# A perceiver block in fp32: router logits from centred rows, with the bias row's share added behind the matmul

## The chip, the cores and the metric

One core of one Trainium2 chip. The metric is device time in microseconds for one launch; the kernel before took 193.56 us (median of 3 runs, 193.21 to 194.05).

## The reference

```python
x = x + xattn(layernorm(x), ctx)             # x 128x256, ctx 12544x256: softmax(ex @ eother.T) @ ctx
x = x + hyena(layernorm(x))                  # projection to 3*256, two long convolutions by FFT, gated
h = layernorm(layernorm(x)) * norm_g + norm_b
se = (layernorm(slot_embeds) * slot_g + slot_b) * scale       # 16 experts x 64 slots, 256 wide
logits = einsum('nd,esd->nes', h, se)                         # 128 x 1024
dispatch = softmax(logits, over n);  combine = softmax(logits, over all slots)
slots = einsum('nd,nes->esd', h, dispatch)
eout = (gelu(slots @ Wg + bg) * (slots @ Wu + bu)) @ Wd + bd  # 16 experts, hidden 512
x = x + combine @ eout
```

## The kernel before

Each engine has its own instruction stream, and semaphores order them. Attention walks the 12544 context rows in 25 groups of up to 512, software-pipelined over PE, ACT, DVE and POOL. Then come the two convolutions (as matmuls with tables), with the slot embeddings normalised by ACT, transposed by PE and copied out by ACT at their end. The router follows: the normalised x2 is transposed, multiplied by `norm_g` and `norm_b` where it leaves PSUM, and gives the logits in pieces of 1, 3 and 4 blocks of 128 slots. The first block's logits are made twice (transposed for the maximum over the rows, and plain with the maximum subtracted by a matmul), so that the first expert pair can start early. Eight expert pairs follow, with their weights streamed in by DMA.

Of the kernel before, what the change touches and what calls it, by code (L numbers as in the profile page):

```python
# [13 lines left out]
def perceiver_kernel(nc, x, ctx_in, xattn_W, proj_w, proj_b, filter_time, norm_g, norm_b,  # L14
# [3 lines left out]
    ALU = mybir.AluOpType  # L18
# [33 lines left out]
    with st:  # L52
# [97 lines left out]
        ones_sq = sb("ones_sq", [P, P], fp32, ffn)  # L150
        diag = sb("diag", [P, P], fp32, ffn)
# [4 lines left out]
        conv.close()  # L156
        gate = sb("gate", [P, 2, F], fp32, ffn)
# [27 lines left out]
        gs_rdy = sem("gs_rdy")  # L185
        shift_rdy, hidT2_rdy = sem("shift_rdy"), sem("hidT2_rdy")
# [12 lines left out]
        z_rdy, zT_ps, xn_rdy, xnT_rdy = sem("z_rdy"), sem("zT_ps"), sem("xn_rdy"), sem("xnT_rdy")  # L199
        L_ps, L_rdy, LT_ps, LT_rdy = sem("L_ps"), sem("L_rdy"), sem("LT_ps"), sem("LT_rdy")  # L200
# [3 lines left out]
        sq_set, diag_rdy, shift_ps, dsum_ps = sem("sq_set"), sem("diag_rdy"), sem("shift_ps"), sem("dsum_ps")  # L204
# [158 lines left out]
        L_BANK = (1, 4, 0)  # L363
        DISP_BANK = (None, 3, 0)
        SLOTS_AT = (((1, 0), (5, 0)), ((4, 0), (5, 0)), ((7, 0), (0, 0)))
        UP_BANK = (2, 0)
        SE_BANK = (6, 4, 2, 6)
# [7 lines left out]
        def _(pe):  # L375
            def keep_busy(n):

                for _ in range(n):
                    nc.tensor.transpose(bank[0][:, 0:P], ident, ident)
# [102 lines left out]
            pe.wait_ge(minus_set, 1)  # L482
            pe.wait_ge(bb_rdy, DK)
# [25 lines left out]
            keep_busy(1)  # L509
            transpose_xh(pe, 1)  # L510
            pe.wait_ge(ld_pw, 32)
# [16 lines left out]
            def transpose_slots(n):  # L528

                k, half = n // 2, n % 2  # L530
                pe.wait_ge(se_rdy, 4 * (half + 1))
                if n == 3:
                    pe.wait_ge(seT_rdy, 1)
                for j in range(4):
                    last = nc.tensor.transpose(bank[SE_BANK[n]][:, j * P:(j + 1) * P],
                                               se[:, 4 * half + j, k * P:(k + 1) * P], ident)
                last.then_inc(seT_ps, 1)

            project(D, 2 * D, 6)

            pe.wait_ge(spec_rdy, 2 * ORDER)
            for o in range(ORDER):
# [15 lines left out]
            for n in range(4):  # L558
                transpose_slots(n)
            keep_busy(6)  # L560
# [6 lines left out]
            keep_busy(4)  # L567
            pe.wait_ge(xnT_rdy, DK)
            pe.wait_ge(seT_rdy, 4)

            def logits(n, chunks=range(DK)):
                lo, hi = PIECES[n]
                for k in chunks:
                    last = nc.tensor.matmul(bank[L_BANK[n]][:, 0:(hi - lo) * P], xnT[:, k, :],  # L574
                                            seT[:, k, lo * P:hi * P], start=(k == 0), stop=(k == DK - 1))
                if k == DK - 1:
                    last.then_inc(L_ps, 1)

            def transposed_logits():

                for k in range(DK):
                    last = nc.tensor.matmul(bank[LT_BANK[0]][:, 0:P], seT[:, k, 0:P], xnT[:, k, :],
                                            start=(k == 0), stop=(k == DK - 1))
                last.then_inc(LT_ps, 1)

            def first_logits():
                for k in range(DK):
                    nc.tensor.matmul(bank[3][:, 0:P], xnT[:, k, :], seT[:, k, 0:P], start=(k == 0), stop=False)

            def shift_logits():  # L590

                pe.wait_ge(sq_set, 1)
                pe.wait_ge(diag_rdy, 1)
                nc.tensor.matmul(bank[3][:, 0:P], ones_sq[:, :], diag[:, :], start=False, stop=True
                                 ).then_inc(shift_ps, 1)

            def dispatch_sums():

                nc.tensor.matmul(bank[2][:, 0:1], disp[:, 0:P], ones_sq[:, 0:1], start=True, stop=True
                                 ).then_inc(dsum_ps, 1)  # L600

            def first_logits_back():
                pe.wait_ge(LT_rdy, 1)
                nc.tensor.transpose(bank[L_BANK[0]][:, 0:P], dT[:, 0, :], ident).then_inc(L_ps, 1)

            def transpose_logits(n):
                lo, hi = PIECES[n]
                pe.wait_ge(L_rdy, n if n == 1 else len(PIECES))
# [5 lines left out]
            def transpose_dispatch(n):  # L614
                lo, hi = PIECES[n]
                pe.wait_ge(dexp_rdy, n)
# [118 lines left out]
            for p in range(PAIRS + 1):  # L735
# [44 lines left out]
        def _(act):  # L780
# [81 lines left out]
            prob_hi(None, 0, GT * P)  # L862
            exps(None, 1, GT * P)
# [8 lines left out]
            spectrum(0)  # L872
# [4 lines left out]
            act.wait_ge(shift_rdy, 1)  # L877
            for j in range(PAIRS):
                nc.scalar.activation(se[:, j, :], se[:, j, :], ACT.Identity, scale=se_rstd[:, j:j + 1],
                                     bias=se_shift[:, j:j + 1]).then_inc(se_rdy, 1)  # L880
            act.wait_ge(gs_rdy, 1)

            for n in range(4):
                act.wait_ge(seT_ps, n + 1)
                k, half = n // 2, n % 2
# [4 lines left out]
            act.wait_ge(zT_ps, 1)  # L890
            k = 1
            nc.scalar.activation(xnT[:, k, :], bank[1][:, k * P:(k + 1) * P], ACT.Identity,
                                 scale=col[:, 3, k:k + 1], bias=col[:, 4, k:k + 1]).then_inc(xnT_rdy, 1)

            act.wait_ge(xn_rdy, 1)
            nc.scalar.activation(xn_hi[:, :], xn[:, :], ACT.Copy).then_inc(xnhi_rdy, 1)

            def dispatch_hi(n):
                lo, hi = PIECES[n]
                act.wait_ge(disp_ps, n)  # L900
# [3 lines left out]
            def copy_logits(done, n):  # L904
                lo, hi = PIECES[n]
                act.wait_ge(L_ps, done + 1)
                nc.scalar.activation(comb[:, lo * P:hi * P], bank[L_BANK[n]][:, 0:(hi - lo) * P], ACT.Copy
                                     ).then_inc(L_rdy, 1)

            def exp_dispatch(n):  # L910

                lo, hi = PIECES[n]
                act.wait_ge(cmax_rdy, n)
# [13 lines left out]

            act.wait_ge(diag_rdy, 1)
            nc.scalar.activation(dT[:, 0, :], bank[LT_BANK[0]][:, 0:P], ACT.Copy).then_inc(LT_rdy, 1)
            act.wait_ge(shift_ps, 1)  # L930
            nc.scalar.activation(disp[:, 0:P], bank[3][:, 0:P], ACT.Exp).then_inc(disp_rdy, 1)
            copy_logits(0, 1)
            copy_slots(0)
            exp_dispatch(1)

            def combine_copy(half):
                act.wait_ge(combT_ps, half + 1)
                act.wait_ge(disp_ps, 2)
# [3 lines left out]
            for p in range(PAIRS):  # L942
                act.wait_ge(gate_rdy, p + 1)
                nc.scalar.activation(gate[:, p % 2, :], gate[:, p % 2, :], ACT.Gelu).then_inc(gelu_rdy, 1)
                if p == 0:
                    copy_logits(1, 2)
                    dispatch_hi(1)
                    copy_logits(2, 0)
# [32 lines left out]
        def _(pool):  # L981
            nc.gpsimd.memset(neg_half[:, :], -0.5).then_inc(const_set, 1)
            nc.gpsimd.memset(zero[:, :], 0.0).then_inc(const_set, 1)
            nc.gpsimd.memset(ones_sq[:, :], 1.0).then_inc(sq_set, 1)
# [28 lines left out]
            power(1, rstd[:, 0:1], mv[:, 1:2], 1)  # L1013
            power(2, se_rstd[:, :], se_mv[:, :, 1], PAIRS)
# [4 lines left out]
        def _(dve):  # L1019
# [26 lines left out]
            nc.vector.memset(negm[:, RING - 1:RING], BIG)  # L1046
            nc.vector.memset(c_hi[:, :, :, D:D + 2].bitcast(fp32), 1.0).then_inc(one_set, 1)
# [316 lines left out]
```

## Time and profile before

| what | value |
|---|---|
| time, median of 3 | 193.56 us |
| profiled execution: its time, its span | 193.79 us, 191.7 us |
| PE busy | 186.6 us (97%) |
| DVE, ACT, POOL busy | 125.7, 108.8, 82.3 us |
| granted PE clock | 1.00 |
| chain that ended last: PE, ACT, DMA, DVE | 93%, 2%, 2%, 1% |

The span is the traced part of one execution. The chain that ended last is followed backwards from the last instruction, at each step to what released it; its shares say which engine set the end.

### The profile page before, as it was taken

Reading aid. Unit: us, or ns where it says so; the run is one execution under the profiler, and the core shown is the slowest. Engines: PE = TensorE matmul, PEld = TensorE weight load, DVE = VectorE, ACT = ScalarE, POOL = GpSimd, SP = SyncE. Lnnn points to the kernel's source line nnn. Section 1 sums busy time; section 2 is a strip of 40 time slices with the busy share of each in tenths; the row PEclk is TensorE's granted clock in tenths of the full one; section 3 lists DMA queues with packets and bytes.
Section 4 is the critical chain, followed back from the end, with each engine's and each line's share of the span. In section 5 each row is a group of like instructions: output and inputs, shape, how many; then the busy total and the mean of one; then the engine's idle time right before and its main releaser. Section 6 shows DMA issues by size and latency. Waiting matters only on the chain.

```text
span 191.7 us, 3968 instructions
## 1 busy us (share of the span) xinstructions
PE 186.6 (97%) x1268; PEld 146.1 (76%) x1268; DVE 125.7 (66%) x272; ACT 108.8 (57%) x226; POOL 82.3 (43%) x61
## 2 busy tenths in 40 slices
PE   6999999999999999999999999999999999999995
PEld 4888999999999989999999989874544645454463
DVE  3376997798778779777778788743663513515542
ACT  3458768776777776776775542967358521113110
POOL 2678879868778767877868013100000000000000
DMA  5999958756775774974494299999999999993300
GB/s 185 322 350 343 335 161 267 260 178 219 235 244 161 270 263 145 326 229 165 140 231 113 96 357 372 355 370 369 379 364 385 286 344 293 284 213 88 87 0 27
DMA packets 25051, 47.01 MB, mean 245 GB/s; under 512 B 1616, under 2 KB 12112, under 8 KB 25040
## 3 DMA queue, kind: packets, MB, share of 16 engines
q1 hardware_dynamic: 23808, 43.52, 68.7%
q10 hardware_dynamic: 1232, 3.35, 7.4%
q8 instruction: 6, 0.10, 0.2%
q14 instruction: 5, 0.04, 0.1%
HBM read 46.73 MB, written 0.13 MB: 244 GB/s over the span
## 4 chain that ended last, share of the span: by engine, by line
PE 93%; ACT 2%; DMA 2%; DVE 1%; issue 0%; SPq 0%; ACTq 0%
PE bank L668 15%; PE bank L413 11%; PE bank L682 6%; PE bank L454 6%; PE bank L458 6%; PE bank L456 6%; PE bank L426 6%; PE bank L430 6%; PE bank L428 6%; PE bank L439 6%; PE bank L730 2%; PE bank L720 2%; PE bank L555 2%; DMA W_sb<-in_L_xattn_W_dram 2%; PE bank L574 2%; PE bank L388 2%
## 5 line engine op out<-in xcount | busy, mean ns | idle before, releaser
L1003 POOL TENSOR_TENSOR c_lo<-raw,c_hi 128x1024 fp32r<-128x1024 f32 (+1 forms) x25 | 54.0, 2158 | 21.0 <-ACT c_hi L799 21.0
L1081 DVE TENSOR_TENSOR cT_lo<-bank,cT_hi 128x512 fp32r<-128x512 f32 (+1 forms) x50 | 31.7, 675 | 9.7 <-ACT cT_hi L826 8.6
L826 ACT ACTIVATE cT_hi<-bank 128x512 fp32r<-128x512 f32 (+1 forms) x48 | 25.6, 584 | 9.8 <-PE bank L413 9.7
L454 PE MATMUL bank<-c_hi,pT_hi 128*128 128x258 f32 x98 | 29.9, 305 | 0.0
L458 PE MATMUL bank<-c_hi,pT_lo 128*128 128x258 f32 x98 | 27.7, 282 | 0.0
L456 PE MATMUL bank<-c_lo,pT_hi 128*128 128x256 f32 x98 | 27.5, 281 | 0.0
L998 POOL TENSOR_TENSOR c_hi<-raw,zero 128x512 fp32r<-128x512 f32 (+1 forms) x25 | 25.7, 1027 | 1.5 <-DMA raw<-in_ctx_dram 1.5
L413 PE MATMUL bank<-tab,raw 128*128 128x128 f32 x196 | 25.6, 273 | 0.2 <-DVE cT_lo L1081 0.2
L833 ACT ACTIVATE pT_hi<-bank 128x512 fp32r<-128x512 f32 (+1 forms) x25 | 14.7, 590 | 14.5 <-PE bank L439 14.5
L413 PEld LDWEIGHTS bank<-tab,raw 128*128 128x128 f32 x196 | 22.1, 141 | 0.8 <-issue 0.3
L426 PE MATMUL bank<-cT_hi,q_hi 128*128 128x512 f32 (+1 forms) x50 | 21.5, 430 | 0.0
L1099 DVE TENSOR_TENSOR pT_lo<-bank,pT_hi 128x512 fp32r<-128x512 f32 (+1 forms) x25 | 17.0, 679 | 5.2 <-ACT pT_hi L833 5.0
L1093 DVE TENSOR_SCALAR_CACHE_REDUCE nsc<-bank,s,negm 128x512 f32<-128x512 f32 (+1 forms) x25 | 19.8, 793 | 0.8 <-PE bank L430 0.7
L841 ACT ACTIVATE prob<-nsc,negm 128x512 f32<-128x512 f32 (+1 forms) x25 | 17.8, 710 | 3.3 <-DVE nsc L1093 2.9
L430 PE MATMUL bank<-cT_hi,q_lo 128*128 128x512 f32 (+1 forms) x50 | 19.5, 390 | 0.0
L428 PE MATMUL bank<-cT_lo,q_hi 128*128 128x512 f32 (+1 forms) x50 | 19.3, 386 | 0.0
L456 PEld LDWEIGHTS bank<-c_lo,pT_hi 128*128 128x128 f32 x98 | 18.7, 190 | 0.0
L454 PEld LDWEIGHTS bank<-c_hi,pT_hi 128*128 128x128 f32 x98 | 18.5, 189 | 0.0
L458 PEld LDWEIGHTS bank<-c_hi,pT_lo 128*128 128x128 f32 x98 | 18.5, 189 | 0.0
L799 ACT ACTIVATE c_hi<-raw 128x512 fp32r<-128x512 f32 (+1 forms) x25 | 15.6, 625 | 0.0
L668 PE MATMUL bank<-early_gu,slots_or_se 128*64 128x512 f32 x64 | 15.2, 600 | 0.0
L1109 DVE SCALAR_TENSOR_TENSOR O<-O,alpha,bank 128x258 f32<-128x258 f32 x25 | 12.1, 482 | 4.3 <-PE bank L458 2.9
(178 smaller groups left out, 291.4 us busy)
## 6 DMA issues: line engine op xcount, KB each, us to landing
raw<-in_ctx_dram SPq DMA_DIRECT2D x24, 512.0 KB, 3.8
bias<-biases_dram ACTq DMA_DIRECT2D x10, 320.0 KB, 7.5
late_gu<-in_L_ffn_Wg_dram SPq DMA_DIRECT2D x3, 1024.0 KB, 10.6
late_gu<-in_L_ffn_Wu_dram SPq DMA_DIRECT2D x3, 1024.0 KB, 11.2
late_d<-in_L_ffn_Wd_dram SPq DMA_DIRECT2D x3, 1024.0 KB, 13.7
early_gu<-in_L_ffn_Wg_dram SPq DMA_DIRECT2D x4, 512.0 KB, 4.8
early_gu<-in_L_ffn_Wu_dram SPq DMA_DIRECT2D x4, 512.0 KB, 4.8
early_d<-in_L_ffn_Wd_dram SPq DMA_DIRECT2D x4, 512.0 KB, 4.9
```

The lines of the kernel that those rows point to most:

```text
L413: last = nc.tensor.transpose(bank[h][:, t * P:(t + 1) * P], raw[:, slot, t, h * P:(h + 1) * P], ident)
L426: nc.tensor.matmul(bank[2 + r][:, 0:n], q_hi[:, h, :], cT_hi[:, r, h, 0:n], start=(h == 0), stop=False)
L428: nc.tensor.matmul(bank[2 + r][:, 0:n], q_hi[:, h, :], cT_lo[:, r, h, 0:n], start=False, stop=False)
L430: last = nc.tensor.matmul(bank[2 + r][:, 0:n], q_lo[:, h, :], cT_hi[:, r, h, 0:n], start=False, stop=(h == DK - 1))
L454: nc.tensor.matmul(bank[6 + r][:, 0:D + 2], ph, c_hi[:, slot, t, :], start=(t == 0), stop=False)
L456: nc.tensor.matmul(bank[6 + r][:, 0:D], ph, c_lo[:, slot, t, :], start=False, stop=False)
L458: last = nc.tensor.matmul(bank[6 + r][:, 0:D + 2], pl, c_hi[:, slot, t, :], start=False, stop=(t == nt - 1))
L668: last = nc.tensor.matmul(bank[b][a * SL:(a + 1) * SL, :], slotsT[:, k, p * P + a * SL:p * P + (a + 1) * SL], w_gu(s, which, a, a + 1)[:, ...
L826: nc.scalar.activation(cT_hi[:, g % 2, h, 0:n], bank[h][:, 0:n], ACT.Copy).then_inc(cThi_rdy, 1)
L998: nc.gpsimd.tensor_tensor(c_hi[:, slot, 0:nt // 2, 0:D], raw[:, slot, 0:nt // 2, :], zero[:, 0:1].unsqueeze(2).broadcast_to([P, nt // 2, D ...
L1003: nc.gpsimd.tensor_tensor(c_lo[:, slot, 0:nt, :], raw[:, slot, 0:nt, :], c_hi[:, slot, 0:nt, 0:D].bitcast(fp32), ALU.subtract).then_inc(cl ...
L1081: nc.vector.tensor_tensor(cT_lo[:, g % 2, h, 0:n], bank[h][:, 0:n], cT_hi[:, g % 2, h, 0:n].bitcast(fp32), ALU.subtract).then_inc(cTlo_rdy, 1)
```

## The change

x2 less its mean is transposed and goes into the logits' matmuls without waiting for the norm's rstd. `norm_g` moves into the slots' columns (`col`), and rstd and the share of `norm_b` (one number for each slot, `beta`) are put on when DVE takes the logits out of PSUM (`finish_logits`). The share needs the row slot_g * norm_b spread over all partitions: DVE makes a diagonal and PE two 128-column matmuls of it in the prologue; DVE takes the products with the raw slots in the attention loop; `beta` is transposed, written to DRAM by ACT's queue, and read back to all partitions (512 KB) behind ACT's copies of the spectra. The first block's logits now take the same path as the others, and its second product, the shift and the sums by matmul are gone. In the convolutions ACT and POOL take over the third projection's way out of PSUM and x1, and half of the slots' normalising and one of the four transposes move ahead.

```diff
@@ PE
+            pe.wait_ge(diag_rdy, DK)
+            for k in range(DK):
+                last = nc.tensor.matmul(bank[7][:, cols(k)], minus[:, :], diag[:, cols(k)], start=True, stop=True)
+            last.then_inc(brow_ps, 1)
...
+                if i == GROUPS:
+                    pe.wait_ge(beta_rdy, 1)
+                    nc.tensor.transpose(bank[3][0:PAIRS, 0:P], beta[:, :], ident).then_inc(betaT_ps, 1)
...
-            keep_busy(1)
+            pe.wait_ge(betaT_rdy, 1)
             transpose_xh(pe, 1)
+            transpose_slots(0)
...
                 if o == 0:
+                    pe.wait_ge(seT_rdy, 1)
                     project(2 * D, 3 * D, 7)
...
-            pe.wait_ge(z_rdy, 1)
+            pe.wait_ge(xc_rdy, 1)
             for k in range(DK):
-                last = nc.tensor.transpose(bank[(7, 1)[k]][:, k * P:(k + 1) * P], xh[:, k * P:(k + 1) * P], ident)
-            last.then_inc(zT_ps, 1)
+                nc.tensor.transpose(bank[XC_BANK[k]][:, 0:P], x_sb[:, cols(k)], ident).then_inc(xcT_ps, 1)
...
-            transposed_logits()
-            first_logits()
+            pe.wait_ge(seT_rdy, 2)
+            for k in range(DK):
+                pe.wait_ge(xcT_rdy[k], 1)
+                logits(0, (k,))
             logits(1, (0,))
-            shift_logits()
+            pe.wait_ge(seT_rdy, 4)
+            transpose_logits(0)
             logits(1, (1,))
+            transpose_dispatch(0)
+            logits(2, (0,), 0)
             gather(0)
-            dispatch_sums()
             transpose_logits(1)
...
-                    logits(2)
-                    first_logits_back()
+                    logits(2, (1,), 0)
+                    logits(2, range(DK), 1)
                     transpose_dispatch(1)
@@ ACT
+            nc.scalar.activation(beta_j, bank[3][0:PAIRS, 0:P], ACT.Copy).then_inc(betaT_rdy, 1)
+            act.wait_ge(betaT_rdy, 1)
+            act.dma_start(share_dram.rearrange("(j p) -> j p", p=P), beta_j).then_inc(st_beta, 16)
+            normalise((0, 1, 2, 3))
...
+            spectrum(0)
             spectrum(1)
+            act.wait_ge(st_beta, 16)
+            act.dma_start(comb[:, :], share_dram.rearrange("(a n) -> a n", a=1).broadcast_to([P, SLOTS])
+                          ).then_inc(ld_beta, 16)
+            slots_evacuated(0)
...
+            exp_dispatch(0)
+            act.wait_ge(disp_ps, 1)
+            nc.scalar.activation(disp[:, 0:P], bank[DISP_BANK[0]][:, 0:P], ACT.Copy).then_inc(disp_rdy, 1)
@@ DVE
+            for k in range(DK):
+                nc.vector.tensor_scalar(diag[:, cols(k)], ident, col[:, 1, k:k + 1], col[:, 4, k:k + 1],
+                                        ALU.mult, ALU.mult).then_inc(diag_rdy, 1)
...
+                    if u < 2:
+                        slot_stats(n, 3 * u)
+                    else:
+                        slot_dot(n, 3 * (u - 2))
...
+            nc.vector.tensor_scalar(x_sb[:, :], x2[:, :], mv[:, 0:1], None, ALU.subtract).then_inc(xc_rdy, 1)
+            dve.wait_ge(xcT_ps, 1)
+            nc.vector.tensor_copy(xnT[:, 0, :], bank[XC_BANK[0]][:, 0:P]).then_inc(xcT_rdy[0], 1)
             dve.wait_ge(rstd_rdy, 4)
...
+            def finish_logits(n):
+                lo, hi = PIECES[n]
+                dve.wait_ge(L_ps, n + 1)
+                dve.wait_ge(ld_beta, 16)
+                nc.vector.scalar_tensor_tensor(out=comb[:, lo * P:hi * P], in0=bank[L_BANK[n]][:, 0:(hi - lo) * P],
+                                               scalar=rstd[:, 0:1], in1=comb[:, lo * P:hi * P],
+                                               op0=ALU.mult, op1=ALU.add).then_inc(L_rdy, 1)
...
+            finish_logits(0)
+            dve.wait_ge(ld_row, 32)
+            dve.wait_ge(z_rdy, 1)
+            link(nc.vector.tensor_tensor(xn[:, :], xh[:, :], g_row[:, 0, :], ALU.mult))
+            dispatch_max(0).then_inc(cmax_rdy, 1)
```

## Rows read from the trace of the kernel before

**Rows 1.** The chain that ended last, prologue to router: start us, us, what.

```profile
10.81 0.34 PE bank L485 x4
...
126.99 0.45 PE bank L588 x4
...
131.95 1.91 PE bank L574 x4
133.86 0.11 PE bank L604
```

**Rows 2.** The timeline of the router: start us, us, engine, line, operation, idle before.

```profile
124.72 0.41 DVE L1216 TENSOR_SCALAR xh<-x,mv,rstd 128x256 f32<-128x256 f32 x1 [0.66 <-POOL rstd L989]
...
128.79 0.61 PE L631 MATMUL bank<-disp,xn 128*128 128x128 f32 x4
...
130.01 1.94 PE L668 MATMUL bank<-early_gu,slots_or_se 128*64 128x512 f32 x8
```

**Rows 3.** DMA issues, whole span: KB each, median us from issue to landing.

```profile
bias<-biases_dram ACTq DMA_DIRECT2D x10, 320.0 KB, 7.5
```

More of the change, by code:

```diff
@@ L149, in perceiver_kernel @@
         rs = sb("rs", [P, 4], fp32, ffn)
-        ones_sq = sb("ones_sq", [P, P], fp32, ffn)
-        diag = sb("diag", [P, P], fp32, ffn)
+        bdot = sb("bdot", [P, PAIRS], fp32, ffn)
+        beta = sb("beta", [P, PAIRS], fp32, ffn)
+        b_neg = sb("b_neg", [P, 1], fp32, ffn)
         conv = ExitStack()
@@ L156, in perceiver_kernel @@
         conv.close()
+        b_row, junk = p_sb[:, 0:D], p_sb[:, D:2 * D]
+        diag, beta_j = p_sb[:, 2 * D:3 * D], p_sb[0:PAIRS, 2 * D + P:3 * D]
+        share_dram = nc.dram_tensor("share_dram", (SLOTS,), fp32, kind="Internal").ap()
         gate = sb("gate", [P, 2, F], fp32, ffn)
@@ L185, in perceiver_kernel @@
         gs_rdy = sem("gs_rdy")
+        diag_rdy, brow_ps, brow_rdy = sem("diag_rdy"), sem("brow_ps"), sem("brow_rdy")
+        betaT_ps, betaT_rdy = sem("betaT_ps"), sem("betaT_rdy")
+        bdot_rdy, beta_rdy, st_beta, ld_beta = sem("bdot_rdy"), sem("beta_rdy"), sem("st_beta"), sem("ld_beta")
+        p2s_rdy, p2_rdy = sem("p2s_rdy"), sem("p2_rdy")
+        linv_rdy, x1_rdy = sem("linv_rdy"), sem("x1_rdy")
+        xc_rdy = sem("xc_rdy")
+        xcT_rdy = [sem(f"xcT_rdy{k}") for k in range(DK)]
         shift_rdy, hidT2_rdy = sem("shift_rdy"), sem("hidT2_rdy")
@@ L198, in perceiver_kernel @@
         prod_rdy, conv_ps = sem("prod_rdy"), sem("conv_ps")
-        z_rdy, zT_ps, xn_rdy, xnT_rdy = sem("z_rdy"), sem("zT_ps"), sem("xn_rdy"), sem("xnT_rdy")
-        L_ps, L_rdy, LT_ps, LT_rdy = sem("L_ps"), sem("L_rdy"), sem("LT_ps"), sem("LT_rdy")
+        z_rdy, xcT_ps, xn_rdy = sem("z_rdy"), sem("xcT_ps"), sem("xn_rdy")
+        L_ps, L_rdy, LT_ps = sem("L_ps"), sem("L_rdy"), sem("LT_ps")
         cmax_rdy, dexp_rdy = sem("cmax_rdy"), sem("dexp_rdy")
@@ L362, in perceiver_kernel @@
         LT_BANK = (6, 7, 1)
-        L_BANK = (1, 4, 0)
-        DISP_BANK = (None, 3, 0)
+        L_BANK = (3, 4, 0)
+        DISP_BANK = (2, 3, 0)
         SLOTS_AT = (((1, 0), (5, 0)), ((4, 0), (5, 0)), ((7, 0), (0, 0)))
         UP_BANK = (2, 0)
-        SE_BANK = (6, 4, 2, 6)
+        SE_BANK = (7, 2, 0, 6)
+        SE_PIECE = ((0, 0), (1, 0), (0, 1), (1, 1))
+        XC_BANK = (7, 1)
         V_BANK, FREQ_BANK, CONV_BANK = (2, 0), (4, 1), (5, 3)
@@ L375, in _, with keep_busy @@
         def _(pe):
-            def keep_busy(n):
+            def keep_busy(n, b=0):
                 for _ in range(n):
-                    nc.tensor.transpose(bank[0][:, 0:P], ident, ident)
+                    nc.tensor.transpose(bank[b][:, 0:P], ident, ident)
             pe.wait_ge(idle_set, 1)
@@ L498, in _ @@
             weigh(None, 0, 0, GT)
+            pe.wait_ge(brow_rdy, 1)
             with pe.Fori(0, LOOPS) as n:
@@ L508, in _, with transpose_slots @@
                 spectrum(o)
-            keep_busy(1)
+            pe.wait_ge(betaT_rdy, 1)
             transpose_xh(pe, 1)
+            def transpose_slots(n):
+                k, half = SE_PIECE[n]
+                pe.wait_ge(se_rdy, 4 * (half + 1))
+                for j in range(4):
+                    last = nc.tensor.transpose(bank[SE_BANK[n]][:, j * P:(j + 1) * P],
+                                               se[:, 4 * half + j, k * P:(k + 1) * P], ident)
+                last.then_inc(seT_ps, 1)
+            transpose_slots(0)
             pe.wait_ge(ld_pw, 32)
@@ L526, in project @@
                 last.then_inc(proj_ps, 1)
[L528 to L537, printed above, removed]
             project(D, 2 * D, 6)
-            pe.wait_ge(spec_rdy, 2 * ORDER)
+            pe.wait_ge(spec_rdy, 2)
             for o in range(ORDER):
@@ L549, in _ @@
                 if o == 0:
+                    pe.wait_ge(seT_rdy, 1)
                     project(2 * D, 3 * D, 7)
+                    pe.wait_ge(spec_rdy, 2 * ORDER)
                 for h in range(2):
@@ L557, in _ @@
                     last.then_inc(conv_ps, 1)
-            for n in range(4):
+            for n in range(1, 4):
                 transpose_slots(n)
-            keep_busy(6)
-            pe.wait_ge(z_rdy, 1)
+            keep_busy(2, 4)
+            pe.wait_ge(xc_rdy, 1)
             for k in range(DK):
-                last = nc.tensor.transpose(bank[(7, 1)[k]][:, k * P:(k + 1) * P], xh[:, k * P:(k + 1) * P], ident)
-            last.then_inc(zT_ps, 1)
-            keep_busy(4)
-            pe.wait_ge(xnT_rdy, DK)
@@ L569, in _, with logits @@
-            pe.wait_ge(seT_rdy, 4)
-            def logits(n, chunks=range(DK)):
+                nc.tensor.transpose(bank[XC_BANK[k]][:, 0:P], x_sb[:, cols(k)], ident).then_inc(xcT_ps, 1)
+            keep_busy(2, 4)
+            def logits(n, chunks=range(DK), part=None):
                 lo, hi = PIECES[n]
+                lo, hi = (lo * P, hi * P) if part is None else (lo * P + part * 2 * P, lo * P + (part + 1) * 2 * P)
+                at = lo - PIECES[n][0] * P
                 for k in chunks:
-                    last = nc.tensor.matmul(bank[L_BANK[n]][:, 0:(hi - lo) * P], xnT[:, k, :],
-                                            seT[:, k, lo * P:hi * P], start=(k == 0), stop=(k == DK - 1))
-                if k == DK - 1:
+                    last = nc.tensor.matmul(bank[L_BANK[n]][:, at:at + hi - lo], xnT[:, k, :],
+                                            seT[:, k, lo:hi], start=(k == 0), stop=(k == DK - 1))
+                if k == DK - 1 and part != 0:
@@ L577, in logits @@
                     last.then_inc(L_ps, 1)
[L579 to L604, printed above, removed]
@@ L606, in transpose_logits @@
             def transpose_logits(n):
                 lo, hi = PIECES[n]
-                pe.wait_ge(L_rdy, n if n == 1 else len(PIECES))
+                pe.wait_ge(L_rdy, n + 1)
                 for c in range(lo, hi):
@@ L615, in transpose_dispatch @@
                 lo, hi = PIECES[n]
-                pe.wait_ge(dexp_rdy, n)
+                pe.wait_ge(dexp_rdy, n + 1)
                 for c in range(lo, hi):
@@ L862, in _ @@
             prob_hi(None, 0, GT * P)
+            act.wait_ge(brow_ps, 1)
+            nc.scalar.activation(b_row, bank[7][:, 0:D], ACT.Copy).then_inc(brow_rdy, 1)
             exps(None, 1, GT * P)
@@ L870, in _, with normalise, slots_evacuated @@
                 step(None, i)
-            spectrum(0)
+            def normalise(tiles):
+                act.wait_ge(shift_rdy, 1)
+                for j in tiles:
+                    nc.scalar.activation(se[:, j, :], se[:, j, :], ACT.Identity, scale=se_rstd[:, j:j + 1],
+                                         bias=se_shift[:, j:j + 1]).then_inc(se_rdy, 1)
+            def slots_evacuated(n):
+                act.wait_ge(gs_rdy, 1)
+                act.wait_ge(seT_ps, n + 1)
+                k, half = SE_PIECE[n]
+                nc.scalar.activation(seT[:, k, half * 512:(half + 1) * 512], bank[SE_BANK[n]][:, :],
+                                     ACT.Identity, scale=col[:, 1, k:k + 1], bias=col[:, 2, k:k + 1]
+                                     ).then_inc(seT_rdy, 1)
+            act.wait_ge(betaT_ps, 1)
+            nc.scalar.activation(beta_j, bank[3][0:PAIRS, 0:P], ACT.Copy).then_inc(betaT_rdy, 1)
+            act.wait_ge(betaT_rdy, 1)
+            act.dma_start(share_dram.rearrange("(j p) -> j p", p=P), beta_j).then_inc(st_beta, 16)
+            normalise((0, 1, 2, 3))
             for k in range(DK):
@@ L875, in _ @@
                 nc.scalar.activation(xhT[:, k, :], bank[XH_BANK[1][k]][:, 0:P], ACT.Copy).then_inc(xhT_rdy, 1)
+            spectrum(0)
             spectrum(1)
[L877 to L885, printed above, removed]
-                nc.scalar.activation(seT[:, k, half * 512:(half + 1) * 512], bank[SE_BANK[n]][:, :],
-                                     ACT.Identity, scale=col[:, 1, k:k + 1], bias=col[:, 2, k:k + 1]
-                                     ).then_inc(seT_rdy, 1)
@@ L890, in _ @@
[L890 to L896, printed above, removed]
+            act.wait_ge(st_beta, 16)
+            act.dma_start(comb[:, :], share_dram.rearrange("(a n) -> a n", a=1).broadcast_to([P, SLOTS])
+                          ).then_inc(ld_beta, 16)
@@ new lines, in _ @@
+            slots_evacuated(0)
+            act.wait_ge(rstd_rdy, 3)
+            act.wait_ge(proj_ps, 4)
+            nc.scalar.activation(p_sb[:, 2 * D:3 * D], bank[7][:, 0:D], ACT.Identity, scale=rstd[:, 0:1]
+                                 ).then_inc(p2s_rdy, 1)
+            normalise((4, 5, 6, 7))
+            act.wait_ge(linv_rdy, 1)
+            nc.scalar.activation(x1[:, :], xn[:, :], ACT.Identity, scale=linv[:, 0:1]).then_inc(x1_rdy, 1)
+            slots_evacuated(1)
+            slots_evacuated(2)
@@ L898, in dispatch_hi @@
+            act.wait_ge(xcT_ps, 2)
+            nc.scalar.activation(xnT[:, 1, :], bank[XC_BANK[1]][:, 0:P], ACT.Copy).then_inc(xcT_rdy[1], 1)
+            slots_evacuated(3)
             def dispatch_hi(n):
                 lo, hi = PIECES[n]
-                act.wait_ge(disp_ps, n)
+                act.wait_ge(disp_ps, n + 1)
                 nc.scalar.activation(disp_hi[:, 0:(hi - lo) * P], bank[DISP_BANK[n]][:, 0:(hi - lo) * P], ACT.Copy
                                      ).then_inc(disphi_rdy, 1)
[L904 to L908, printed above, removed]
@@ L910, in exp_dispatch @@
             def exp_dispatch(n):
                 lo, hi = PIECES[n]
-                act.wait_ge(cmax_rdy, n)
+                act.wait_ge(cmax_rdy, n + 1)
                 for c in range(lo, hi):
@@ L925, in copy_slots @@
                                      ).then_inc(slots_rdy, 1)
[L928 to L932, printed above, removed]
+            exp_dispatch(0)
+            act.wait_ge(disp_ps, 1)
+            nc.scalar.activation(disp[:, 0:P], bank[DISP_BANK[0]][:, 0:P], ACT.Copy).then_inc(disp_rdy, 1)
             copy_slots(0)
+            act.wait_ge(xn_rdy, 1)
+            nc.scalar.activation(xn_hi[:, :], xn[:, :], ACT.Copy).then_inc(xnhi_rdy, 1)
             exp_dispatch(1)
@@ L937, in combine_copy @@
                 act.wait_ge(combT_ps, half + 1)
-                act.wait_ge(disp_ps, 2)
+                act.wait_ge(disp_ps, 3)
                 nc.scalar.activation(combT[:, 4 * half:4 * half + 4, :].rearrange("p j n -> p (j n)"),
@@ L945, in _ @@
                 if p == 0:
-                    copy_logits(1, 2)
                     dispatch_hi(1)
-                    copy_logits(2, 0)
                     copy_slots(1)
@@ L983, in _ @@
             nc.gpsimd.memset(zero[:, :], 0.0).then_inc(const_set, 1)
-            nc.gpsimd.memset(ones_sq[:, :], 1.0).then_inc(sq_set, 1)
             pool.wait_ge(const_set, 2)
@@ L1012, in _ @@
             split_ctx(None, LAST, LAST % RING, LAST_T)
-            power(1, rstd[:, 0:1], mv[:, 1:2], 1)
-            power(2, se_rstd[:, :], se_mv[:, :, 1], PAIRS)
+            power(1, se_rstd[:, :], se_mv[:, :, 1], PAIRS)
+            power(2, rstd[:, 0:1], mv[:, 1:2], 1)
+            pool.wait_ge(p2s_rdy, 1)
+            nc.gpsimd.tensor_tensor(p_sb[:, 2 * D:3 * D], p_sb[:, 2 * D:3 * D], pb[:, 2 * D:3 * D], ALU.add
+                                    ).then_inc(p2_rdy, 1)
             power(3, rstd[:, 0:1], mv[:, 1:2], 1)
@@ L1046, in _ @@
             nc.vector.memset(negm[:, RING - 1:RING], BIG)
+            nc.vector.memset(bdot[:, :], 0.0).then_inc(bdot_rdy, 1)
             nc.vector.memset(c_hi[:, :, :, D:D + 2].bitcast(fp32), 1.0).then_inc(one_set, 1)
@@ L1053, in _, with slot_dot, row_sum @@
             nc.vector.tensor_scalar(WW[:, 1, :], bank[7][:, 0:D + 1], -1.0, None, ALU.mult).then_inc(WW_rdy, 1)
+            dve.wait_ge(ld_ident, 16)
+            for k in range(DK):
+                nc.vector.tensor_scalar(diag[:, cols(k)], ident, col[:, 1, k:k + 1], col[:, 4, k:k + 1],
+                                        ALU.mult, ALU.mult).then_inc(diag_rdy, 1)
             def slot_stats(loop, j):
-                if loop is None:
-                    nc.vector.bn_stats(se_stat[:, j, :], se[:, j, :]).then_inc(stat_rdy, 1)
-                else:
-                    nc.vector.bn_stats(se_stat[:, bass.ds(loop + j, 1), :].rearrange("p j s -> p (j s)"),
-                                       se[:, bass.ds(loop + j, 1), :].rearrange("p j d -> p (j d)")
-                                       ).then_inc(stat_rdy, 1)
+                nc.vector.bn_stats(se_stat[:, bass.ds(loop + j, 1), :].rearrange("p j s -> p (j s)"),
+                                   se[:, bass.ds(loop + j, 1), :].rearrange("p j d -> p (j d)")
+                                   ).then_inc(stat_rdy, 1)
+            def slot_dot(loop, j):
+                dve.wait_ge(bdot_rdy, loop * 2 + (1 if j == 0 else 2))
+                nc.vector.scalar_tensor_tensor(out=junk, in0=se[:, bass.ds(loop + j, 1), :].rearrange("p j d -> p (j d)"),
+                                               scalar=1.0, in1=b_row, op0=ALU.mult, op1=ALU.mult,
+                                               accum_out=bdot[:, bass.ds(loop + j, 1)]).then_inc(bdot_rdy, 1)
+            def row_sum():
+                dve.wait_ge(bdot_rdy, 2 * LOOPS + 1)
+                nc.vector.tensor_scalar(junk, b_row, 1.0, 0.0, ALU.mult, ALU.add, accum_out=b_neg[:, 0:1]
+                                        ).then_inc(bdot_rdy, 1)
             def slot_variance():
-                dve.wait_ge(stat_rdy, PAIRS)
+                dve.wait_ge(stat_rdy, 2 * LOOPS)
                 for j in range(PAIRS):
@@ L1072, in slot_shift @@
             def slot_shift():
-                dve.wait_ge(rstd_rdy, 3)
+                dve.wait_ge(rstd_rdy, 2)
                 nc.vector.scalar_tensor_tensor(out=se_shift, in0=se_mv[:, :, 0], scalar=-1.0, in1=se_rstd[:, :],
                                                op0=ALU.mult, op1=ALU.mult).then_inc(shift_rdy, 1)
+                dve.wait_ge(bdot_rdy, 2 * LOOPS + 2)
+                link(nc.vector.scalar_tensor_tensor(out=beta[:, :], in0=se_mv[:, :, 0], scalar=b_neg[:, 0:1],
+                                                    in1=bdot[:, :], op0=ALU.mult, op1=ALU.subtract))
+                nc.vector.scalar_tensor_tensor(out=beta[:, :], in0=beta[:, :], scalar=scale_b[:, 0:1],
+                                               in1=se_rstd[:, :], op0=ALU.mult, op1=ALU.mult).then_inc(beta_rdy, 1)
             def ctx_lo(loop, g, n):
@@ L1119, in step @@
                     running_max(loop, i, (GT if full else tiles_of(i)) * P)
+                if i == LAST:
+                    slot_shift()
                 if 1 <= i <= GROUPS:
@@ L1141, in _ @@
             dve.wait_ge(ld_scale, 16)
+            dve.wait_ge(diag_rdy, DK)
             for i in (1, 2):
-                last = nc.vector.tensor_scalar(col[:, i, :], col[:, i, :], scale_b[:, 0:1], None, ALU.mult)
+                last = nc.vector.scalar_tensor_tensor(out=col[:, i, :], in0=col[:, i, :], scalar=scale_b[:, 0:1],
+                                                      in1=col[:, 3, :], op0=ALU.mult, op1=ALU.mult)
             last.then_inc(gs_rdy, 1)
             dve.wait_ge(ld_se, 16)
+            dve.wait_ge(brow_rdy, 1)
             with dve.Fori(0, LOOPS) as n:
@@ L1148, in _ @@
                     step(n, FIRST + u)
-                    if u == 0:
-                        slot_stats(n, 0)
+                    if u < 2:
+                        slot_stats(n, 3 * u)
+                    else:
+                        slot_dot(n, 3 * (u - 2))
+            slot_variance()
+            row_sum()
             for i in range(FIRST + RING * LOOPS, GROUPS + 2):
                 step(None, i)
-                if i < FIRST + RING * LOOPS + PAIRS - LOOPS:
-                    slot_stats(None, i - FIRST - RING * LOOPS + LOOPS)
             update_output(None, LAST - 1)
@@ L1171, in _ @@
             nc.vector.tensor_tensor(mv[:, 1:2], mv[:, 1:2], l_eps, ALU.add).then_inc(var_rdy, 1)
-            slot_variance()
             def projected(dst, b, lo, n):
@@ L1178, in _ @@
             dve.wait_ge(ld_pw, 32)
-            dve.wait_ge(rstd_rdy, 2)
+            dve.wait_ge(rstd_rdy, 3)
             for h in range(2):
@@ L1182, in _ @@
                 projected(vbuf[:, 0, cols(h)], V_BANK[h], h * P, P).then_inc(v_rdy, 1)
-            dve.wait_ge(proj_ps, 3)
-            link(projected(p_sb[:, D:2 * D], 6, D, D))
             for o in range(ORDER):
@@ L1192, in _ @@
                 if o == 0:
-                    dve.wait_ge(proj_ps, 4)
-                    link(projected(p_sb[:, 2 * D:3 * D], 7, 2 * D, D))
-                    slot_shift()
+                    dve.wait_ge(proj_ps, 3)
+                    link(projected(p_sb[:, D:2 * D], 6, D, D))
                 for h in range(2):
@@ L1202, in _ @@
                         if h == 0:
-                            link(nc.vector.reciprocal(linv[:, :], total))
-                            link(nc.vector.tensor_scalar(x1[:, :], y[:, :], linv[:, 0:1], None, ALU.mult))
-                    else:
+                            nc.vector.reciprocal(linv[:, :], total).then_inc(linv_rdy, 1)
+                    else:
+                        dve.wait_ge(p2_rdy, 1)
+                        dve.wait_ge(x1_rdy, 1)
                         link(nc.vector.tensor_tensor(xn[:, cols(h)], bank[CONV_BANK[h]][:, 0:P],
@@ L1217, in _ @@
                                     ).then_inc(z_rdy, 1)
-            dve.wait_ge(ld_row, 32)
-            dve.wait_ge(z_rdy, 1)
-            dve.wait_ge(zT_ps, 1)
-            nc.vector.tensor_scalar(xnT[:, 0, :], bank[7][:, 0:P], col[:, 3, 0:1], col[:, 4, 0:1],
-                                    ALU.mult, ALU.add).then_inc(xnT_rdy, 1)
-            link(nc.vector.tensor_tensor(xn[:, :], xh[:, :], g_row[:, 0, :], ALU.mult))
-            nc.vector.tensor_tensor(xn[:, :], xn[:, :], g_row[:, 1, :], ALU.add).then_inc(xn_rdy, 1)
+            def finish_logits(n):
[5 more added lines that the diff above has]
+                                               op0=ALU.mult, op1=ALU.add).then_inc(L_rdy, 1)
             def dispatch_max(n):
@@ L1235, in inverse_sums @@
                 lo, hi = PIECES[n]
-                dve.wait_ge(dexp_rdy, n)
+                dve.wait_ge(dexp_rdy, n + 1)
                 link(nc.vector.reciprocal(cinv[:, lo:hi], csum[:, lo:hi]))
@@ L1252, in copy_slots @@
                                       ).then_inc(slots_rdy, 1)
-            link(dispatch_max(0))
-            nc.vector.tensor_scalar(diag[:, :], ident, cmax[:, 0:1], None, ALU.mult).then_inc(diag_rdy, 1)
+            finish_logits(0)
[3 more added lines that the diff above has]
+            dispatch_max(0).then_inc(cmax_rdy, 1)
+            nc.vector.tensor_tensor(xn[:, :], xn[:, :], g_row[:, 1, :], ALU.add).then_inc(xn_rdy, 1)
+            finish_logits(1)
             copy_slots(0)
-            dve.wait_ge(dsum_ps, 1)
-            link(nc.vector.reciprocal(cinv[:, 0:1], bank[2][:, 0:1]))
             dispatch_max(1).then_inc(cmax_rdy, 1)
@@ L1269, in _ @@
                         dve.wait_ge(hid_rdy, p - 1)
-                    if p in (1, 4):
-                        inverse_sums({1: 1, 4: 2}[p])
+                    if p in (0, 1, 4):
+                        inverse_sums({0: 0, 1: 1, 4: 2}[p])
                     nc.vector.scalar_tensor_tensor(out=gate[:, p % 2, :], in0=bank[(6, 7)[p % 2]][:, :],
@@ L1275, in _ @@
                     if p == 0:
+                        finish_logits(2)
                         dispatch_lo(1)
```

1 line of the change is left out of this document (removed).

## Prediction

> PE sets the end nearly everywhere: it goes through the attention loop and the experts without a pause, and only the stretch between them, some 20 us, waits for other engines. So a PE instruction added to the prologue is paid in full, and a shorter router is gained in full.
>
> Paid: the row of norm_b is two matmuls of 128 columns, and two of those in fp32 took 0.45 us in the router; they go in just ahead of the products at 10.81 us, where PE runs without a gap [rows 1]. The transpose of the share adds about 0.1 us. DVE's products with the slots in the loop should fit into its short waits for ACT and cost nothing.
>
> Gained: x2 less its mean no longer waits for rstd, which held the old row back by 0.66 us [rows 2]. The first block's new way (out by DVE, transpose, maximum, exp, transpose, copy) has more handoffs than the old one, but it starts earlier; by the durations of the same operations before I get its gather at about 128.2 instead of 128.79 us, and without the sums behind it the first expert at about 129.2 instead of 130.01 us: 0.85 us [rows 2]. A quarter of the last piece's logits moves into PE's wait for the first softmax, and the first block's transpose back falls away: 1.91 / 4 + 0.11, some 0.55 us [rows 1]. The convolutions stay about even: a filler matmul goes, but PE may wait a little for ACT's first copy of the slots. Sum: 0.55 - 0.85 - 0.55, about -0.85 us.
>
> The strongest way to the other side is the share's trip through DRAM: it is read from about 116.3 us on beside the weights, and 320 KB on that queue took 7.5 us; if 512 KB take in proportion 12 us, it lands at 128.3 instead of the 125.8 us at which DVE wants it, and the kernel takes about 195.2 us [rows 3].
>
> I predict 192.7 us, with a range of 191.7 to 193.8 us; the chances are 0.40 for faster by over 0.5%, 0.45 for within 0.5% and 0.15 for slower by over 0.5%.

## The result and the profile after: slower by 2.2%

The changed kernel takes 198.22 us (median of 10 runs, 196.18 to 199.29) beside 193.55 us before (192.91 to 194.16): ratio 1.0219, 95% interval 1.0179 to 1.026, 4.7 us. The times hang together with PE's granted clock: of the twelve runs whose clock is on record (two of them, 199.23 and 199.56 us, are not among the ten of the median), the three with a clock of 0.998 or more took 196.18, 196.82 and 197.02 us, the nine others, at 0.981 to 0.991, took 197.28 to 199.56 us. The profiled execution is one of the nine (199.23 us, clock 0.981); its span is 197.2 us, beside 191.7 us before.

The page of the changed kernel: busy time of the engines and, by 40 slices of the span, PE's busy tenths and granted clock.

```profile
span 197.2 us, 4032 instructions
PE 189.1 (96%) x1263; PEld 148.1 (75%) x1263; DVE 137.8 (70%) x302; ACT 109.7 (56%) x228; POOL 83.2 (42%) x61
...
PE   7779999999999999999999999999999999999995
...
PEclk9975999999999999999999999999999999999999
```

PE is less busy than before in the second and third slices, and the clock falls in the third and fourth; from there on the picture is the one before. The timeline of the changed kernel's prologue, PE, DVE and POOL:

```profile
6.84 1.03 PE L426 MATMUL bank<-tab,raw 128*128 128x128 f32 x8
7.27 2.18 POOL L1014 TENSOR_TENSOR c_lo<-raw,c_hi 128x1024 fp32r<-128x1024 f32 x1
7.38 3.15 DVE L1072 TENSOR_SCALAR p_sb<-tab,col 128x128 f32<-128x128 f32 x2
...
9.41 1.04 POOL L1009 TENSOR_TENSOR c_hi<-raw,zero 128x512 fp32r<-128x512 f32 x1
10.46 1.28 DVE L1116 TENSOR_TENSOR cT_lo<-bank,cT_hi 128x512 fp32r<-128x512 f32 x2
11.28 1.42 PE L426 MATMUL bank<-tab,raw 128*128 128x128 f32 x8 [2.51 <-DVE cT_lo L1116]
...
12.50 1.06 PE L502 MATMUL bank<-p_sb,minus 128*128 128x128 f32 x4
...
14.92 0.77 PE L439 MATMUL bank<-cT_hi,q_hi 128*128 128x512 f32 x1
```

The same places before: the first and the second group's transposes and the first scores.

```profile
7.54 1.03 PE L413 MATMUL bank<-tab,raw 128*128 128x128 f32 x8
...
9.64 1.17 PE L413 MATMUL bank<-tab,raw 128*128 128x128 f32 x8 [0.17 <-DVE cT_lo L1081]
...
11.46 0.48 PE L426 MATMUL bank<-cT_hi,q_hi 128*128 128x512 f32 x1
```

DVE's two diagonals (L1072) fill 7.38 to 10.53 us. They take 2.16 and 1.08 us, and each ends within 0.1 us behind one of POOL's two operations (which end at 9.45 and 10.45 us). DVE's next work, which releases the banks for PE's second group of transposes, starts only then, and PE waits 2.51 us. After the wait PE's own work takes longer: the first product of the scores 0.77 us, where the same product took 0.48 us before. The windows of 1 us show why (us, busy us with the number of instructions of PE, PEld, DVE, ACT, POOL, then the granted clock, DMA share, GB/s):

```profile
9.00:10.00 1.00, 0.00 (x0) 0.00 (x0) 1.00 (x2) 0.18 (x1) 1.00 (x2) 1.00 0.99 390
10.00:11.00 1.00, 0.00 (x0) 0.00 (x0) 1.00 (x2) 0.00 (x0) 0.45 (x1) 1.00 1.01 332
...
12.00:13.00 1.00, 1.00 (x7) 1.00 (x6) 0.25 (x1) 0.80 (x2) 0.00 (x0) 0.53 1.10 367
...
17.00:18.00 1.00, 1.00 (x4) 0.70 (x4) 0.04 (x1) 0.00 (x0) 0.18 (x1) 0.50 0.00 0
18.00:19.00 1.00, 1.00 (x7) 1.00 (x6) 0.78 (x2) 0.28 (x1) 0.00 (x0) 0.56 0.00 0
19.00:20.00 1.00, 1.00 (x7) 0.87 (x6) 0.65 (x2) 1.00 (x3) 0.00 (x0) 1.00 0.89 242
```

PE stands still in two of the windows, and from 12 to 19 us its clock is at half, 1.2 GHz instead of 2.4. From the first group's transposes (6.84 us) to the first scores (14.92 us) it takes 8.08 us; before it took 11.46 - 7.54 = 3.92 us.

The router does come out shorter. These lines of the changed kernel's timeline answer to [rows 2]:

```profile
128.22 0.29 DVE L1247 TENSOR_TENSOR xn<-bank,p_sb 128x128 f32<-128x128 f32 x1 [0.26 <-PE bank L581]
...
130.49 0.34 DVE L1257 TENSOR_SCALAR x_sb<-x,mv 128x256 f32<-128x256 f32 x1
...
134.85 0.71 PE L629 MATMUL bank<-disp,xn 128*128 128x128 f32 x4
...
135.93 1.94 PE L671 MATMUL bank<-early_gu,slots_or_se 128*64 128x512 f32 x8
137.79 1.56 PE L599 MATMUL bank<-seT,xnT 128*128 128x256 f32 x6
```

Before, the first of them was this line:

```profile
121.70 0.29 DVE L1206 TENSOR_TENSOR xn<-bank,p_sb 128x128 f32<-128x128 f32 x1 [0.20 <-PE bank L555]
```

From the last convolution's first product on DVE (128.22 us, before 121.70 us) to the first expert (135.93 us, before 130.01 us) it takes 7.71 instead of 8.31 us. The last piece's logits behind it take six matmuls where the whole piece took 1.91 us before [rows 1]; from the start of the first expert's gate to that of its other half it takes 3.69 instead of 4.22 us. The share itself lands in time, 6.7 us after its issue at 120.94 us, about 5 us ahead of its use at 132.41 us; its line of the DMA answers to [rows 3]:

```profile
comb<-share_dram ACTq DMA_DIRECT2D x1, 512.0 KB, 6.7
```

### The profile page after: what moved, and what is told of

It reads as the page before. It is cut to its first block and busy times, and to the rows that moved or that the text cites. A ratio compares the mean times of both kernels' runs of the same rounds, so it can differ in the third digit from the quotient of the medians.

```text
span 197.2 us, 4032 instructions
## 1 busy us (share of the span) xinstructions
PE 189.1 (96%) x1263; PEld 148.1 (75%) x1263; DVE 137.8 (70%) x302; ACT 109.7 (56%) x228; POOL 83.2 (42%) x61
## 5 line engine op out<-in xcount | busy, mean ns | idle before, releaser
L426 PE MATMUL bank<-tab,raw 128*128 128x128 f32 x196 | 26.4, 279 | 2.5 <-DVE cT_lo L1116 2.5
L426 PEld LDWEIGHTS bank<-tab,raw 128*128 128x128 f32 x196 | 22.9, 144 | 3.3 <-issue 2.9
L439 PE MATMUL bank<-cT_hi,q_hi 128*128 128x512 f32 (+1 forms) x50 | 22.1, 443 | 0.0
L441 PE MATMUL bank<-cT_lo,q_hi 128*128 128x512 f32 (+1 forms) x50 | 19.8, 395 | 0.0
L452 PE MATMUL bank<-tab,prob 128*128 128x128 f32 x98 | 14.9, 273 | 0.7 <-ACT prob L844 0.7
```

The source lines that it names most:

```text
L426: last = nc.tensor.transpose(bank[h][:, t * P:(t + 1) * P], raw[:, slot, t, h * P:(h + 1) * P], ident)
L439: nc.tensor.matmul(bank[2 + r][:, 0:n], q_hi[:, h, :], cT_hi[:, r, h, 0:n], start=(h == 0), stop=False)
L441: nc.tensor.matmul(bank[2 + r][:, 0:n], q_hi[:, h, :], cT_lo[:, r, h, 0:n], start=False, stop=False)
```

## Experiments: what held the diagonals, and what the wait cost

Theory A: the diagonals can't run while POOL works in SBUF; that makes PE wait, and the wait brings the clock down. Rival B: the form of the operation is slow by itself. Rival C: the cost lies in the attention loop. Three kernels ran beside the kernel before (193.39 us, 13 runs).

### POOL's first subtraction behind the diagonals

```diff
                 pool.wait_ge(chi2_rdy, times(loop, g + 1))
+                if loop is None and g == 0:
+                    pool.wait_ge(diag_rdy, DK)
```

> POOL's first subtraction (c_lo of group 0) waits until DVE's two diagonal operations are done; nothing else differs from the changed kernel. Theory A, DVE and POOL can't both be in SBUF here, so the diagonals took 1.08 and 2.16 us only because POOL was busy from 7.27 to 10.45 us: they take about 0.3 us each, PE's wait of 2.51 us ahead of the second group's transposes shrinks below 0.6 us, the granted clock stays 1.00 between 10 and 20 us, and the kernel takes 192.7 to 194 us. Rival B, two scalars by pointer or the table as input make this form slow by itself: the two still take 3.2 us in sum and the kernel stays at 197 to 199 us. Rival C, the cost lies in the attention loop and its last groups (0.99 us for each product with the slots): the prologue gets shorter, but the time stays above 195.5 us.

It took 194.76 us (193.58 to 196.15, 10 runs), ratio to before 1.0075 (1.0035 to 1.0116): two thirds of the loss are gone. The diagonals of the changed kernel, and then of this one, by line (min/median/max in ns, first and last start):

```profile
L1072 DVE TENSOR_SCALAR p_sb<-tab,col x2: 1076/1616/2155, 7.4 to 9.5; 128x128 f32<-128x128 f32 x2
```

```profile
L1074 DVE TENSOR_SCALAR p_sb<-tab,col x2: 340/340/341, 7.6 to 7.8; 128x128 f32<-128x128 f32 x2
...
8.28 1.29 DVE L1118 TENSOR_TENSOR cT_lo<-bank,cT_hi 128x512 fp32r<-128x512 f32 x2
8.32 2.19 POOL L1016 TENSOR_TENSOR c_lo<-raw,c_hi 128x1024 fp32r<-128x1024 f32 x1 [1.25 <-DVE p_sb L1074]
9.12 1.16 PE L426 MATMUL bank<-tab,raw 128*128 128x128 f32 x8 [0.17 <-DVE cT_lo L1118]
```

The same two operations take 0.34 us each when POOL stands still, PE waits 0.17 us, as it did before the change, and the clock stays 1.00. B falls. C falls as the main cause. The median lies above the 192.7 to 194 us that A gave, though, and the runs spread over 2.6 us, all at a clock of 1.00.

### A filler in PE's wait

```diff
+            keep_busy(20, 5)
             transpose_ctx(None, 1, 1)
```

> Twenty transposes of the identity (about 2.2 us of PE) stand in PE's wait ahead of the second group's transposes; DVE's diagonals stay as slow as in the changed kernel. If the wait costs twice, once by itself and once through the granted clock of 0.50 from 12 to 19 us, the clock stays 1.00 here and the kernel takes 195.5 to 196.5 us, 2 to 2.5 us less than the changed one. If the clock's fall is no part of the loss, or has another cause than PE's idle time, the time stays at 197 to 199 us.

It took 196.37 us (196.25 to 196.47, 4 runs), ratio 1.0127 (1.0066 to 1.0188), with a clock of 0.999 or 1.0 in every run. From its timeline, with the filler (L392) and the second group's transposes behind it, and one of its windows of 1 us:

```profile
8.45 2.44 DVE L1073 TENSOR_SCALAR p_sb<-tab,col 128x128 f32<-128x128 f32 x2
...
9.67 2.35 PE L392 MATMUL bank<-tab 128*128 128x128 f32 x20
...
11.86 1.04 PE L426 MATMUL bank<-tab,raw 128*128 128x128 f32 x8
```

```profile
12.00:13.00 1.00, 1.00 (x12) 1.00 (x10) 0.61 (x3) 0.51 (x2) 0.00 (x0) 1.00 1.07 364
```

The diagonals are still held (1.45 and 1.08 us), so the second group is still late, and the clock is given back: 198.22 - 196.37, about 1.9 us by the medians. The two profiled executions give more. From the second group's transposes to the fourth's PE takes 20.50 - 11.28 = 9.22 us in the changed kernel and 17.72 - 11.86 = 5.86 us here, 3.4 us less. Against that, PE came to the first transposes 1.07 us later here (at 7.91 instead of 6.84 us), ahead of all that the edit touches.

### The row alone, on the kernel before

```diff
+            dve.wait_ge(ld_ident, 16)
+            for k in range(DK):
+                nc.vector.tensor_scalar(p_sb[:, 2 * D + k * P:2 * D + (k + 1) * P], ident, col[:, 1, k:k + 1], col[:, 4, k:k + 1],
+                                        ALU.mult, ALU.mult).then_inc(row_diag, 1)
...
+            pe.wait_ge(row_diag, DK)
+            for k in range(DK):
+                nc.tensor.matmul(bank[7][:, cols(k)], minus[:, :], p_sb[:, 2 * D + k * P:2 * D + (k + 1) * P], start=True, stop=True)
```

> The kernel before with only the prologue part of the change: DVE's two diagonals and PE's two 128-column matmuls (their row is not used). Theory A: this alone makes the diagonals take about 3 us, PE wait 2 to 2.5 us and the granted clock fall, and costs as much as the whole change or more: 197.5 to 199.5 us. Rival C: it costs the matmuls' 0.45 us and little else, 194 to 195 us.

It took 196.44 us (196.39 to 199.36, 4 runs), ratio 1.013 (1.0051 to 1.0208): 3.0 us for an operation pair and two matmuls. That is less than A's 197.5 us and more than C's 195. Three of its four runs kept the clock (0.998 to 1.0); the fourth, at 0.983, took 199.36 us. From its timeline (L389 is the second half of the product of W with itself, L414 the transposes of the context):

```profile
6.99 1.92 PE L389 MATMUL bank<-W_sb 128*128 128x257 f32 x4
...
8.70 1.39 PE L414 MATMUL bank<-tab,raw 128*128 128x128 f32 x8
...
9.29 1.82 DVE L1060 TENSOR_SCALAR p_sb<-tab,col 128x128 f32<-128x128 f32 x2
...
11.86 1.16 PE L414 MATMUL bank<-tab,raw 128*128 128x128 f32 x8 [0.87 <-DVE cT_lo L1089]
```

The second half of the product of W with itself ran late, so that the diagonals met only the end of POOL's subtraction and its next copy (0.82 and 1.08 us) and PE waited 0.87 us. Not all of the loss is the row's. From the first transposes to the first scores PE takes 14.11 - 8.70 = 5.41 us instead of 3.92 us, so 1.49 us of the 2.7 us between the two spans (194.4 and 191.7 us) lie there, 0.44 us of them the two matmuls. The other 1.16 us lie ahead of the first transposes (8.70 instead of 7.54 us), where neither the diagonals nor their matmuls have begun. There PE's matmuls are slow at first in every profile and fast from some moment on (0.63 us for 256 columns, and then 0.38 us for 257), and this moment differs: in this run they were still slow at 8 us, in the changed kernel fast from 5.3 us. In the seven profiles the first transposes begin at 6.84 to 8.70 us, though PE's program is the same up to there. What sets the moment is not shown. So the row alone brings the held diagonals and a wait, and the fall of the clock in one run of four; its 3.0 us hold a late start too.

What was left over in the first of the three kernels led to two more, beside 193.43 us of before (19 runs, 192.64 to 195.41).

### POOL fully behind the diagonals

```diff
+            pool.wait_ge(diag_rdy, DK)
             for g in range(RING):
                 split_ctx(None, g, g, GT)
```

> As the kernel in which POOL's first subtraction waits for the diagonals, but POOL's first copy (c_hi of group 0, 1.04 us) waits for them too. That kernel's profile was as long as the one before (191.7 us), but its runs spread from 193.6 to 196.2 us. Theory A: in its longer runs the first context rows come so late that POOL's copy meets the diagonals, and they are held up by up to 1.04 us each; with the copy behind them the spread falls below 0.8 us and the median to 193.4 to 194.0 us. Rival: the spread comes from the share's trip through DRAM or from elsewhere behind the prologue; then it stays at 2 us or more and the median at 194.5 to 195 us.

It took 193.98 us (193.03 to 196.11, 10 runs), ratio 1.0008 (0.9972 to 1.0045). The median is the one that A gave. The spread is not: 193.03 to 194.43 us in nine runs and 196.11 us in one, and the kernel before spread by 2.8 us beside it. That the longer runs with only the subtraction behind came from POOL's copy meeting the diagonals fits the median, but no trace shows it, and PE's start, which moves by up to 1.9 us between the profiles, would spread the runs too.

### DVE's tail reordered as well

```diff
-            slot_variance()
-            row_sum()
             for i in range(FIRST + RING * LOOPS, GROUPS + 2):
...
                     running_max(loop, i, (GT if full else tiles_of(i)) * P)
+                if i == FIRST + RING * LOOPS and loop is None:
+                    slot_variance()
+                    row_sum()
```

> As the run beside it, and DVE takes the slots' variances and the row's sum of the 23rd step behind that step's running maximum and not ahead of the step. In the traces of the changed kernel and of the one with POOL's subtraction behind the diagonals, PE waits 0.51 us for the exponentials there and its last matmuls of attention end about 1 us later than before, measured from the last full step. If DVE's work in front of the maximum (0.63 + 0.85 + 0.41 us) is the cause, the wait falls away and the kernel takes 0.5 to 0.9 us less than the run beside it. If the transpose of the share or DVE's products in the loop are the cause, it takes the same time within 0.3 us.

The timeline of the kernel with POOL fully behind, and then of this one, at the 23rd step (the matmuls L452 are the transposes of the exponentials):

```profile
104.46 0.63 DVE L1099 BATCH_NORM_AGGREGATE se_mv<-se_stat 128x2 f32<-128x6 f32 x8
105.13 0.84 DVE L1101 TENSOR_SCALAR se_mv<-se_mv 128x8 f32<-128x8 f32 x1
105.88 0.41 DVE L1093 TENSOR_SCALAR_CACHE_REDUCE p_sb<-p_sb 128x256 f32<-128x256 f32 x1
...
106.88 0.80 DVE L1129 TENSOR_SCALAR_CACHE_REDUCE nsc<-bank,s,negm 128x512 f32<-128x512 f32 x1
107.72 0.72 ACT L844 ACTIVATE prob<-nsc,negm 128x512 f32<-128x512 f32 x1 [1.45 <-DVE nsc L1129]
108.50 0.66 PE L452 MATMUL bank<-tab,prob 128*128 128x128 f32 x4 [0.51 <-ACT prob L844]
```

```profile
105.66 0.81 DVE L1129 TENSOR_SCALAR_CACHE_REDUCE nsc<-bank,s,negm 128x512 f32<-128x512 f32 x1
106.58 0.71 ACT L844 ACTIVATE prob<-nsc,negm 128x512 f32<-128x512 f32 x1
107.06 0.17 DVE L1101 TENSOR_SCALAR se_mv<-se_mv 128x8 f32<-128x8 f32 x1
108.04 0.60 PE L452 MATMUL bank<-tab,prob 128*128 128x128 f32 x4
```

PE's wait is gone. From the last group's transposes to the spectra's first matmul it takes 112.51 - 103.64 = 8.87 us instead of 112.92 - 103.22 = 9.69 us (before 8.69 us), 0.82 us less. The operation on 8 columns (L1101) takes 0.17 us here and 0.84 us beside POOL's work, the diagonals' behaviour once more. The time, 193.61 us (193.02 to 195.1, 10 runs), ratio 0.9989 (0.9953 to 1.0026), is 0.37 us lower by the medians, less than the 0.5 to 0.9 us expected; the intervals overlap, so only the trace shows this part. In this profile PE began its first transposes 0.39 us later than in the one beside it (7.70 and 7.31 us), which takes back half of it.

## Why the prediction was wrong

Predicted were 192.7 us, 0.85 us less than before; it became 198.22 us, 4.7 us more.

**The main cause: two small DVE operations in the prologue meet POOL.** The prediction priced the new row of norm_b at PE's two matmuls, 0.45 us, and gave DVE's two 128x128 diagonals ahead of them no price. That is the step that failed. In the changed kernel the two took 2.16 and 1.08 us, until the POOL operations of that time had ended; DVE's next work came that much later, and PE waited 2.51 us for it. With all of POOL's context work put behind the diagonals, and nothing else changed, they took 0.34 us each, PE's wait was 0.17 us as before the change, and the kernel took 193.98 us, 1.0008 times the time before (0.9972 to 1.0045), instead of 1.0219. The row alone, set into the kernel before, took that one to 196.44 us, with the diagonals at 0.82 and 1.08 us and a wait of 0.87 us in its profile; 1.16 us of the 2.7 us in that profile lay in a later start of PE, ahead of the row's work. What the POOL operations hold up is told by the rows of the changed kernel. The diagonals (one input in SBUF, output in SBUF) end 0.08 to 0.09 us behind the end of a POOL operation. The ten products with the slots (two inputs in SBUF, 256 columns) take 0.52 to 1.08 us, and each ends 0.28 us behind the end of a POOL operation that ran when it started. The subtractions that take one input from PSUM took 0.67 to 0.69 us for 512 columns all 48 times, with POOL at work or not. The Trainium skill states this as a rule ("SBUF — State Buffer", section "Who interferes with whom"): DVE and GpSimd (POOL) share one pair of SBUF ports, an exclusive lock for the whole instruction; a `tensor_scalar` can take it, and a DVE operation with two SBUF inputs contends with a GpSimd operation that reads SBUF. The trace agrees: the diagonals ended within 0.1 us of POOL's operations.

**The wait cost a second time through the clock.** PE did nothing from 8.77 to 11.28 us, and from 12 to 19 us its granted clock was 0.50 to 0.56, at 1.2 GHz, so that the first product of the scores took 0.77 us instead of 0.48 us. With twenty transposes in the wait the clock stayed at 1.00, the diagonals stayed held up, and the kernel took 196.37 us, about 1.9 us less by the medians. In the profiles the clock cost more: from the second group's transposes to the fourth's PE took 9.22 us in the changed kernel, 5.86 us with the twenty transposes and 5.98 us with POOL behind the diagonals, so 3.2 to 3.4 us. The wait itself is seen from the first group's transposes to the second's: 4.44 us in the changed kernel and 2.10 us with POOL behind the diagonals, 2.3 us. That the clock is worth less by the medians is in part a matter of PE's start, which moves from execution to execution. In the seven profiles the first transposes began at 6.84 us (the changed kernel) to 8.70 us, before anything that the kernels do differently on PE, and with the twenty transposes at 7.91 us. What sets the start is not shown. The prediction knew of no wait here and so had no such term.

**DVE's added work in the loop did not cost nothing.** The prediction said that the products with the slots fit into DVE's short waits. In the loop itself they do: the last full step takes PE 4.14 us in both kernels, although a product takes 0.96 us on average. At the loop's end they do not: the slots' variances and the row's sum stood ahead of a running maximum, one of their operations took 0.84 us beside POOL, and PE waited 0.51 us for the exponentials. In the kernel with POOL behind the diagonals the stretch from the last group's transposes to the spectra took 9.69 us, before 8.69 us; with the variances and the sum put behind the maximum it took 8.87 us. The transpose of the share, for which 0.1 us had been allowed, is in this.

**ACT's copy of the row was not counted.** It takes 0.38 us ahead of the second exponentials, and PE waited 0.18 us for those. From the fourth group's transposes to the fifth's it takes 20.36 - 15.39 = 4.97 us with the copy (in the kernel with POOL behind the diagonals), and 4.70 us both before and in the kernel that had only the row's diagonals and matmuls.

**The other terms held, if not all in size.** In the kernel with POOL behind the diagonals the two matmuls of the row cost 4.36 - 3.92 = 0.44 us between the first transposes and the first scores (predicted 0.45). The new way of the first block of slots to the first expert gained 0.60 us in the changed kernel (predicted 0.85), the move of a quarter of the last logits and the dropped transpose 0.53 us (0.55), and the convolutions took 10.19 us from the spectra to the last product's first half, with POOL behind the diagonals, instead of 10.26 us (predicted about even). Two of the predicted terms were added up a little wrong: 130.01 - 129.2 is 0.81 us and not 0.85, and 1.91 / 4 + 0.11 is 0.59 us and not 0.55, which leaves the sum as it was. The share's trip through DRAM, feared as the way to a loss with 12 us, took 6.7 us and landed about 5 us early; the loss had another place.

The sum of the kernel with POOL behind the diagonals closes by its profile: from the spectra to the first expert it takes 17.90 instead of 18.57 us, so 0.44 + 0.27 + 1.00 - 0.67 - 0.53 = +0.51 us. The spans differ by 0.49 us (192.2 and 191.7), as a start 0.23 us earlier and experts 0.21 us longer nearly cancel; the medians give 193.98 - 193.43 = +0.55 us. So even without the collision no gain was left: what the router gained, the row and DVE's tail took back.

## What to carry to other kernels

Before a short DVE operation with its operands in SBUF is put where other engines wait for DVE, look what POOL does at that time: it can take as long as POOL's operation, not its own 0.3 us. Then order it, as here, where POOL waits for it; moving it, or letting its input come from PSUM, as the subtractions that POOL did not hold, was not tried. A new wait of PE like this one of 2.51 us is to be priced twice, with the stretch behind it at half the clock as the worse case; and work put ahead of a step's first result for another engine has to be looked at there, even where the engine has time to spare on the average.

## What was not expected of the hardware

An operation on 8 columns took 0.17 us alone and 0.84 us beside POOL, so the size of a DVE operation says nothing about what it can lose. And the clock fell in most runs of one program and not in others: the changed kernel ran at a clock of 0.998 or more in 3 of 12 runs and at 0.981 to 0.991 in 9, up to 3.4 us apart (196.18 to 199.56 us). Only one of the nine has a trace, so how long PE waited in the other runs is not known. Besides, PE's first matmuls went from 0.63 us for 256 columns to 0.38 us for 257 at a moment of their own in every execution, between some 5 and 9 us, although the profile's windows give a granted clock of 1.00 there.
